# Tower kernel: the experts' turned matrices are copied by ACT, and two of five small loads are issued by SP

### What is the reference?

```python
def tok(x, ...):                       # involution
    y = relu((conv1_w @ x + conv1_b - bn_mean) * (bn_gamma * rsqrt(bn_var + EPS)) + bn_beta)
    wdyn = conv2_w @ y + conv2_b       # 9 taps for each pixel
    return einsum('bckhw,bkhw->bchw', unfold(x), wdyn)
def ffn(x, route_id, Wi, bi, Wr, br, Ws, bs, Wo, bo):
    h = relu(flat @ Wi.T + bi)
    for l in range(2):
        shared = h @ Ws[l, 0] + bs[l, 0]
        routed = h @ Wr[l, e].T + br[l, e]      # e: the expert of the token's segment, of 16
        h = relu(shared + routed + h)
    return h @ Wo.T + bo
h = tok(x); h = h + attn(layernorm(h)); h = h + ffn(layernorm(h))
```

### What does the change do?

ACT issues bn_var, bn_mean and conv1_b, in this order, before the taps; SP issues bn_gamma and bn_beta ahead of all its other loads. The nine copies of turned matrices out of PSUM go from DVE's program to ACT's, as ACT activations with Copy, at the same place of the order of steps.

```diff
@@ sync
             n_in = {}
 
+            load(squeeze_in, s_cp[:, 1:2], rows(A["L0_tok_bn_gamma"], GROUPS))
+            load(squeeze_in, s_cp[:, 2:3], rows(A["L0_tok_bn_beta"], GROUPS))
             load(squeeze_in, consts[:, :], A["constants"][:, 0:consts.shape[1]])
...
-            assert n_in == {squeeze_in: 3, weights_in: WEIGHT_LOADS}, n_in
+            assert n_in == {squeeze_in: 5, weights_in: WEIGHT_LOADS}, n_in
@@ scalar
-            for k, name in enumerate(("conv1_b", "bn_gamma", "bn_beta", "bn_mean", "bn_var")):
+            for k, name in ((4, "bn_var"), (3, "bn_mean"), (0, "conv1_b")):
                 act.dma_start(s_cp[:, k:k + 1], rows(A["L0_tok_" + name], GROUPS)).then_inc(squeeze_in, 16)
...
+            def experts(im):
+                for n in range(8):
+                    act.wait_ge(filled[6 + n % 2], n // 2 + 1)
+                    act.activation(e_turn[n // 4][:, 4 * (n % 4):4 * (n % 4) + 4, :],
+                                   psum[:, 6 + n % 2, :].rearrange("p (e k) -> p e k", e=4),
+                                   ACT.Copy).then_inc(freed[6 + n % 2], 1)
+                act.wait_ge(filled[6], EXPERT_TURNS[6])
+                act.activation(e_bT[:, :, :].rearrange("p e l -> p l e"),
+                               psum[:, 6, 0:LAYERS * EXPERTS].rearrange("p (l e) -> p l e", l=LAYERS),
+                               ACT.Copy).then_inc(freed[6], 1)
...
-                  first={"prepare": prepare})
+                  first={"prepare": prepare}, second={"experts": experts})
@@ vector, experts
                 dve.tensor_tensor(e_b[:, 0, :], e_b[:, 0, :], e_b[:, 1, :], ALU.add).then_inc(experts_sum, 1)
-                for n in range(8):
-                    dve.wait_ge(filled[6 + n % 2], n // 2 + 1)
-                    dve.tensor_copy(e_turn[n // 4][:, 4 * (n % 4):4 * (n % 4) + 4, :],
-                                    psum[:, 6 + n % 2, :].rearrange("p (e k) -> p e k", e=4)
-                                    ).then_inc(freed[6 + n % 2], 1)
-                dve.wait_ge(filled[6], EXPERT_TURNS[6])
-                dve.tensor_copy(e_bT[:, :, :].rearrange("p e l -> p l e"),
-                                psum[:, 6, 0:LAYERS * EXPERTS].rearrange("p (l e) -> p l e", l=LAYERS)
-                                ).then_inc(freed[6], 1)
```

### What did one profiled run look like?

One profiled execution on the slowest core, in us unless ns is written; L12 is line 12 of the kernel. 1 busy time (PEld: TensorE's weight loads), 2 busy tenths in 40 slices (PEclk: granted clock), 3 DMA queues, 4 the chain that ended last, 5 costly groups with the idle time before them and its releaser, 6 DMA issues.

```text
span 770.4 us, 16903 instructions
## 1 busy us (share of the span) xinstructions
PE 666.4 (87%) x6201; PEld 472.0 (61%) x6201; DVE 619.7 (80%) x1495; ACT 533.4 (69%) x912; POOL 445.0 (58%) x650
## 2 busy tenths in 40 slices
PE   1877774997499999999999999999999878988887
PEld 0455753576367776767676667667866756554534
DVE  6785878898899989999898989988999868785311
ACT  0132301876488988798878897989798868789852
POOL 0057137828981899089918892789368942733300
PEclk9788758999599999999999999999999999999999
DMA  6232009000500052005200430043010300030123
GB/s 88 65 54 63 2 6 161 2 2 1 78 2 9 16 98 51 8 16 85 63 8 16 71 77 9 15 72 77 1 24 15 77 3 20 21 71 22 43 68 69
DMA packets 60982, 31.68 MB, mean 41 GB/s; under 512 B 42660, under 2 KB 55780, under 8 KB 60900
## 3 DMA queue, kind: packets, MB, share of 16 engines
q1 hardware_dynamic: 59424, 30.59, 21.0%
q10 hardware_dynamic: 1476, 0.01, 0.1%
HBM read 20.09 MB, written 10.50 MB: 40 GB/s over the span
## 4 chain that ended last, share of the span: by engine, by line
PE 35%; DVE 29%; ACT 14%; POOL 13%; issue 7%; DMA 1%; ACTq 0%; POOLq 0%; DVEq 0%
POOL st L492 5%; PE psum L1048 4%; DVE bn L825 3%; ACT normed L598 3%; DVE ge_lo L940 3%; PE psum L1196 3%; PE psum L1191 3%; PE psum L1177 3%; PE psum L1140 3%; PE psum L1090 2%; POOL h L523 2%; DVE z L913 2%; DVE y L802 2%; PE psum L1203 2%; DVE zn L836 2%
## 5 line engine op out<-in xcount | busy, mean ns | idle before, releaser
L482 POOL TENSOR_TENSOR st<-bn 128x16 f32<-128x16 f32 x48 | 28.1, 586 | 222.9 <-DVE bn L825 222.3
L492 POOL TENSOR_TENSOR st<-st,neg_half 128x16 f32<-128x16 f32 x48 | 141.9, 2956 | 3.7
L611 ACT ACTIVATE gelu<-psum,b_col 128x512 f32<-128x512 f32 x128 | 84.0, 685 | 18.3 <-PE psum L1164 11.8
L940 DVE TENSOR_TENSOR ge_lo<-gelu,ge_hi 128x1024 f16<-128x1024 f32 x64 | 79.2, 1238 | 9.8 <-ACT ge_hi L616 9.2
L598 ACT ACTIVATE normed<-h,st 128x64 f32<-128x64 f32 x256 | 86.4, 428 | 0.8 <-POOL st L532 0.8
L825 DVE BATCH_NORM_STATS2 bn<-h 128x6 f32<-128x64 f32 x512 | 70.0, 210 | 3.5 <-ACT h L560 3.2
L616 ACT ACTIVATE ge_hi<-gelu 128x1024 f16<-128x1024 f32 x64 | 67.6, 1057 | 6.1 <-ACT gelu L611 0.4
L1196 PE MATMUL psum<-hid_b,ew 128*128 128x512 f32 x128 | 66.8, 606 | 2.8 <-ACT hid_b L624 2.7
L1191 PE MATMUL psum<-hid_a,ew 128*128 128x512 f32 x128 | 66.5, 602 | 0.3 <-ACT hid_a L620 0.3
L554 ACT ACTIVATE xpatch<-psum 108x512 f32<-108x512 f32 x64 | 36.4, 594 | 43.7 <-PE psum L1056 43.4
L1203 PEld LDWEIGHTS psum<-fo_w,hid_c 128*128 128x128 f32 x512 | 61.8, 192 | 0.8
(11 more groups left out here) (208 smaller groups left out, 1866.8 us busy)
## 6 DMA issues: line engine op xcount, KB each, us to landing
ew<-expert_w SPq DMA_DIRECT2D x64, 129.0 KB, 2.1
out<-h SPq DMA_DIRECT2D x64, 128.0 KB, 2.4
xpad<-in_x SPq DMA_DIRECT2D x8, 288.0 KB, 5.3
xpad<-in_x SPq DMA_DIRECT2D x8, 272.0 KB, 4.3
xpad<-in_x SPq DMA_DIRECT2D x8, 256.0 KB, 6.5
expert_w<-sp SPq DMA_DIRECT2D x2, 1024.0 KB, 10.4
xpad<-in_x SPq DMA_DIRECT2D x8, 240.0 KB, 6.5
z3T<-in_constants SPq DMA_DIRECT2D x1, 134.0 KB
```

The lines of the kernel that those rows point to most:

```text
L492: link(pool.tensor_tensor(s[:, 7, :], s[:, 6, :], neg_half[:, 0:HT], ALU.pow))
L611: act.activation(gelu[:, u % 2, f, :], psum[:, b, :], ACT.Gelu, bias=b1_col[:, f:f + 1]).then_inc(freed[b], 1)
L940: dve.tensor_tensor(ge_lo[:, u % 3, :, :], gelu[:, u % 2, :, :], ge_hi[:, u % 3, :, :], ALU.subtract).then_inc(ge_low, 1)
```

### How long did it take before?

| what | value |
|---|---|
| median of 3 runs | 772.19 us |
| the profiled execution, its time | 772.22 us |
| its span in the profile | 770.4 us |
| mean granted TensorE clock | 0.941 of full speed |
| busy: PE / DVE / ACT / POOL | 87% / 80% / 69% / 58% of the span |
| the chain that ended last | PE 35%, DVE 29%, ACT 14%, POOL 13%, issue 7%, DMA 1% |

### What happened to the run time?

Run time went down by 0.52%.

| what | before | after |
|---|---|---|
| median of 22 runs each, beside each other | 772.59 us (769.64 to 778.66) | 769.30 us (764.17 to 773.79) |
| ratio of the times | | 0.9948, 95% interval 0.9927 to 0.9969 |
| the profiled execution: its time, its span | 772.22 us, 770.4 us | 767.93 us, 766.1 us |
| mean granted TensorE clock | 0.941 | 0.945 |

The kernel became faster by 0.5%, which is 4.0 us by the ratio (2.4 to 5.6 us by its interval) and 3.3 us by the medians. The single runs of one kernel lie 9 us apart, so that the timing alone hardly resolves parts of one or two microseconds. The traces show where such a part arises, but their ends scatter as the times do.

A forecast was written before the change was run, and what follows sets the result against it. PE and DVE were taken to bound the steady state, both edits acting once, in the lead-in; 772.2 - 1.7 (copies) - 0.3 (loads) = 770.2 us, range 768.4 to 772.0 us.

The forecast's parts named there:

- 1.7 us from the copies: Experts' turn: ACT copies while DVE sums, PE's third group starts 1.75 us sooner, what follows moves along; -1.7 us.
- 0.3 us from the loads: Lead-in: five small loads arrive 1 to 2.5 us sooner, mostly lost; from -0.9 to +0.7 us, taken as -0.3 us.
- forecast start of PE's third bank: Experts' turn: ACT copies at about 104.95 us, so PE's third group starts near 105.7 us, 1.75 us sooner.
- PE sets the pace at 0.97 us a bank with either engine: Experts' turn, from the third group: PE sets the pace, so DVE's 6.3 us of saved copies bring nothing more.
- The writing moves with it: After the experts' turn: the writing of the experts moves with PE's end, within the -1.7 us.
- Most of the loads' gain is lost: Lead-in: of the 1 to 2.5 us by which small loads arrive sooner, most is lost at PE's need for SP's weights.
- hold PE back: Lead-in, L979: two more SP issues of about 0.74 us, less a 0.6 us wait, push weight loads up to 0.9 us back.
- the 3.5 us assumed: Lead-in: a small load takes some 3.5 us to arrive, so SP's weights were there only shortly ahead of PE.

The follow-up runs named there:

- PE kept at work: Against the kernel after: 16 PE matmuls of ones, result unread, added in three groups where PE stood idle in the lead-in; one run, 769.07 us.

### Why was the prediction right?

The time was forecast at 770.2 us, 2.0 us less, as the sum of 1.7 us from the copies and 0.3 us from the loads; measured were 3.3 us less by the medians (769.30 us), 4.0 us (2.4 to 5.6) by the ratio. The direction and the place were right, the size too small: by the ratio it is twice the forecast, and taken from the 772.19 us that the forecast started from it gives 768.2 us, just below the lower bound of 768.4 us. The main mechanism was foreseen; how near the median came is in part luck.

- **The main cause is the copies' move to ACT.** Before, PE turned two banks and stood until DVE, in order, had finished its second sum of 2.29 us and the first copy. ACT stood idle there and now copies as soon as the first bank is full. From the first turn to the attend matmul PE needed 9.64 us before and 7.46 us after. With the copies alone on ACT it needed 7.37 us, and the kernel took 769.87 us against 772.26 us beside it (ratio 0.9973, 0.9945 to 1.0001); with the loads alone changed it needed 9.65 us, and the ratio was 0.9997 (0.9976 to 1.0019). The interval of the copies alone just reaches 1, no change. A second comparison agrees with it: the whole change took 769.30 us, the loads alone 771.51 us in other rounds. By plain means of the single runs (an estimate) the copies' move brings 2.1 us beside the old loads (1.9 us either way) and 2.1 us beside the new (1.6 us either way), together 2.1 us, 1.2 us either way.
- **"1.7 us" was a little small: 2.2 us.** The forecast start of PE's third bank was about right (1.87 us behind the first, 3.55 us before, so 1.68 us sooner where 1.75 us were forecast). The step that failed is that PE sets the pace at 0.97 us a bank with either engine, so that the copies bring nothing more. In this stretch a bank is turned, copied, and turned again, and the copy is part of the loop: the copies of one bank start 1.87 us apart on ACT (103.86, 105.73 us), 1.96 us on DVE, the difference of about 0.09 us being that of the copies (0.60 against 0.69 us). Over the three rounds left this gives 0.3 us. The other 0.2 us of the 0.5 us come at the end of the stretch, where the granted clock was 0.77 from 108 to 110 us after the change and 0.50 before; the forecast had no term for it. (The forecast put the copies taken from DVE at 6.3 us; they were 5.7 us, which enters no sum.)
- **"The writing moves with it" failed by 0.6 us.** ACT's first split waited for the expert biases' write, a small write that counts on the same semaphore as two writes of 1 MB. It landed 15.3 us behind its issue, at 128.15 us, and DVE had ended at 127.46 us; before it landed 13.1 us behind its issue, 1.3 us ahead of the need. From attend to split 18.01 us passed, before 17.38 us. The wait isn't tied to the copies' engine: it came in two of three traces that share the semaphore and have ACT's copies, and in one of two with DVE's. A kernel in which that write has its own semaphore had 17.38 us, but there the write was early enough in any case, so that this cure is argued and not shown. Why the write took 13.1 us once and 15.3 us another time stays open.
- **"Most of the loads' gain is lost" agrees with the traces, its reason only in part.** The reason given was that SP's last weight load, issued later, would hold PE back. DVE's first preparation started at 8.80 us, not 10.92; PE's first use of the weights moved from 27.37 to 26.80 us only. SP's last weight load was issued 1.75 us later, not 0.9, but PE used it 1.99 us behind its issue without a wait in the record, so it arrived sooner than the 3.5 us assumed. What took the gain in this trace was the clock, which the forecast left out: the third and fourth pair of convolution matmuls took 1.92 and 1.32 us, where they had taken 1.02 us each. With PE kept at work in between, the third took 1.03 us, and PE then stood 0.45 us for that weight load, which arrived 2.0 us behind its issue: in that run the forecast's reason came true. The longer times aren't due to the loads, though: with the copies alone moved and the loads as before they took 1.91 and 1.60 us.
- **How much of the loads' gain lasts stays open.** The experts' turn started at 103.92 and 104.97 us in two traces with the old loads, at 102.71, 103.39 and 104.94 us in three with the new (the run with the added matmuls left out): on average 0.8 us sooner, with a scatter that is larger. By the means of the single runs the loads bring 1.0 us, beside either engine's copies, with an interval (1.5 or 1.9 us either way) that holds zero.

The 4.3 us between the spans of the two profiled executions aren't this gain carried to the end. ACT's first split came 2.76 us sooner, but the first store of an image only 0.99 us (282.81 against 283.80 us), the fifth 2.07 us, the last 4.32 us. These steps go with falls of the granted clock that only one of the two has: after the change 0.94 from 260 to 280 us, before it 0.93 from 400 to 420 us and 0.91 from 620 to 640 us, where the other has 1.00. In the other traces, too, little of the copies' gain is left at the first store: from the turn to that store 179.88 and 180.20 us pass with DVE's copies, 180.10, 179.78, 179.39 and 176.83 us with ACT's, and the first three of these four have a dip of the granted clock from 260 to 280 us (0.94, 0.91, 0.92) that the others lack. Whether the change makes that dip likelier was not tested. So that the gain reaches the end rests on the timed runs and not on the traces, and why their middle is 4.0 us stays open.

### What carries over to other kernels?

When PE and a copying engine alternate over two PSUM banks, look first at which engine's program order the first copy stands in, not at who is busiest: a copy behind a long operation stops PE two banks later, and an engine that stands idle at that time removes the gap, here 1.6 us. The duration of the copy is part of the pace even where PE looks busy. And when a start is moved forward in the lead-in, follow every load that its engine still has to issue. Look also at what a semaphore counts beside what the waiting step needs: here a small write, landing last, held a step for 0.6 us in some executions. And compare more than one trace before a difference of one microsecond is put down to a change.

### What did the runs show of the hardware?

The granted clock of PE was at one of its two levels (1.2 and 2.4 GHz; a value between them is the mean of a stretch), and it changed at other points in each trace. Between the stores of two images in the middle of the run 78.3 to 78.5 us pass when no fall occurs (78.43 us in the trace of before, from 283.80 to 362.23 us). In the run in which the biases' write had its own semaphore one image took 79.92 us, from 282.78 to 362.70 us. The windows of that run:

```profile
320.00:340.00 20.00, 19.05 (x212) 13.14 (x212) 18.29 (x47) 17.93 (x26) 12.11 (x24) 0.95 0.08 22
340.00:360.00 20.00, 19.66 (x189) 13.21 (x188) 17.51 (x67) 16.15 (x35) 16.35 (x26) 0.96 0.45 69
360.00:380.00 20.00, 19.48 (x163) 14.67 (x162) 16.95 (x27) 17.93 (x34) 18.75 (x27) 1.00 0.32 74
```

The columns are the stretch, busy time of PE, PE's weight loads, DVE, ACT and POOL, then the granted clock, the DMA share and GB/s. The two stretches with 0.95 and 0.96 are where that image lost about 1.5 us. In the trace of before an image with such a dip (0.93 from 400 to 420 us, 0.98 from 420 to 440 us) took 79.73 us. From the fifth store to the last, 159.9 and 160.1 us passed in the two traces with 1.00 from 620 to 640 us, 162.3 to 162.5 us in the four with 0.91 there. How much of the 9 us of scatter this explains wasn't settled: over the 23 runs of the kernel before, a higher mean clock goes with a shorter time only loosely (correlation -0.47). The Trainium skill, "TensorE: Matmul & The Clock Gate", section "Part 1: The HAM clock gate", says that the activity window is free-running, so that the same kernel has a different number of slow matmuls from run to run. The traces agree on the varying: with the same loads and the same program up to there, the second pair of convolution matmuls took 1.91 us with the whole change and 1.20 us in the run with the own semaphore. That the window is free-running no run here shows.

A DMA of 0.2 KB arrived 2.0 us behind its issue (the last weight load, in the run with PE kept at work). A write of 16 KB to DRAM in 8-byte pieces took 13.1 to 15.3 us from the start of its issue behind two writes of 1 MB, the second of which took 13.3 to 14.7 us itself, so that how much is due to the small pieces isn't shown. The Trainium skill, "DMA: Bandwidth & Descriptors", section "Anatomy of one DMA", gives a fixed cost of about 2.0 us for a DMA issued by another engine, GpSimd. The small load issued by SP took the same 2.0 us here.
